# An order made from longer TensorE steps and handoffs, and the mixing as one product over 128 channels

**Profile.** How to read it: one execution, slowest core, us unless ns; L and a number is a source line. 1 busy time by engine, 2 the same in 40 slices (tenths; PEclk the granted TensorE clock), 3 DMA queues, 4 the chain that set the end, 5 groups by cost and what they waited for, 6 DMA issues and landing times.

```text
span 14990.7 us, 152204 instructions
## 1 busy us (share of the span) xinstructions
PE 7316.3 (49%) x45113; PEld 3708.6 (25%) x45113; DVE 6043.4 (40%) x17780; ACT 6782.6 (45%) x8224; POOL 6699.8 (45%) x7060
## 2 busy tenths in 40 slices
PE   3345543454534555445544455445554455534557
PEld 2222222222222222222222222222222222222234
DVE  4444334333443434443344333444334433444343
ACT  1245642455424554345533455235552355524464
POOL 4444444444444444444444444444444444444430
PEclk6667776677766776677766777667776677766677
DMA  2111111111111111111111111111111111212325
GB/s 63 52 45 36 32 41 48 43 34 35 42 48 42 34 35 45 46 41 32 37 45 46 40 32 40 43 48 37 33 40 43 48 37 32 59 61 65 98 59 163
DMA packets 453939, 712.05 MB, mean 47 GB/s; under 512 B 146576, under 2 KB 261136, under 8 KB 451472
## 3 DMA queue, kind: packets, MB, share of 16 engines
q0 software_dynamic: 225792, 462.87, 10.4%
q1 hardware_dynamic: 227312, 239.24, 5.0%
HBM read 595.58 MB, written 105.96 MB: 47 GB/s over the span
## 4 chain that ended last, share of the span: by engine, by line
another core or an unknown queue 35%; DVE 16%; issue 15%; PE 14%; ACT 13%; DVEq 6%; DMA 1%; SPq 0%; POOL 0%; ACTq 0%; POOLq 0%
ACT tanh L1705 11%; DVEq L1234 6%; PE score_ps L1873 6%; DVE pool_mem L1399 3%; DVE newton L1268 2%; PE value_ps L1902 2%; DVE rstd L1270 2%; PE side_ps L1805 1%; DVE bst L1275 1%; PE turn_ps L1774 1%; DVE y L1402 1%; DVE expoT L1468 1%; PE chain_ps L1842 1%; DVE mv L1277 1%
## 5 line engine op out<-in xcount | busy, mean ns | idle before, releaser
L1705 ACT ACTIVATE tanh<-key_rep,query 128x896 f32<-128x896 f32 (+7 forms) x6400 | 5546.4, 951 | 3956.7 <-remote 1312.8
L1215 POOL DMA_INDIRECT pool_mem<-patches_odd,pool_mem x3528 | 3349.6, 949 | 3973.1 <-DVE y L1402 2949.3
L1215 POOL DMA_INDIRECT pool_mem<-patches_even,pool_mem x3528 | 3350.0, 950 | 3884.3 <-DVE y L1402 2783.6
L1873 PE MATMUL score_ps<-tanh,score_w 128*32 128x512 f32 (+3 forms) x24320 | 3543.7, 632 | 1786.7 <-ACT tanh L1705 883.4
L1873 PEld LDWEIGHTS score_ps<-tanh,score_w 128*32 128x32 f32 x24320 | 860.1, 125 | 3895.2 <-issue 2744.8
L1902 PE MATMUL value_ps<-values,expoT 128*128 128x129 f32 (+1 forms) x5200 | 1019.8, 343 | 563.2 <-issue 372.4
L1399 DVE TENSOR_TENSOR pool_mem<-pool_mem 128x384 f32<-128x384 f32 x2352 | 1136.5, 554 | 46.3 <-issue 42.3
L1715 ACT ACTIVATE expo<-score_ps,tiny 128x896 f32<-128x896 f32 (+9 forms) x416 | 384.6, 924 | 1495.2 <-remote 771.5
L1902 PEld LDWEIGHTS value_ps<-values,expoT 128*128 128x128 f32 (+1 forms) x5200 | 882.5, 244 | 690.2 <-issue 477.8
L1402 DVE TENSOR_REDUCE y<-pool_mem 128x64 f32<-128x2304 f32 x392 | 1000.9, 2553 | 54.4 <-issue 26.0
L1774 PE MATMUL turn_ps<-ident,expo 128*128 128x128 f32 (+1 forms) x2632 | 581.0, 346 | 756.0 <-DVE expoT L1468 421.7
(11 more groups left out here) (166 smaller groups left out, 6169.6 us busy)
## 6 DMA issues: line engine op xcount, KB each, us to landing
pool_mem<-in_weight SPq DMA_DIRECT2D x64, 1024.0 KB, 8.9
pool_mem<-patches_even,pool_mem POOLq DMA_INDIRECT x3528
pool_mem<-patches_odd,pool_mem POOLq DMA_INDIRECT x3528
patches_even<-pool_mem SPq DMA_DIRECT2D x104, 256.0 KB, 2.0
patches_odd<-pool_mem SPq DMA_DIRECT2D x104, 256.0 KB
pool_mem<-in_x SPq DMA_DIRECT2D x56, 224.0 KB
x_tok<-in_x SPq DMA_DIRECT2D x192, 64.0 KB
x_d<-x SPq DMA_DIRECT2D x192, 64.0 KB
```

The lines of the kernel that those rows point to most:

```text
L1215: pool.indirect_dma_start(gathered[:, b, j * 4 * CG:(j + 1) * 4 * CG], None, patches_flat[int(odd)], bass.IndirectOffsetOnAxis(ap=index[:, ...
L1705: nc.scalar.activation(tanh[:, TANH_AT[ui][0]:TANH_AT[ui][1]], key_rep[:, lo:lo + w], ACT.Tanh, bias=query[:, col:col + 1]).then_inc(tanh_ ...
L1873: last = mm(score_ps[32 * col:32 * col + 32, ci % 2, lo:hi], score_w[:, place], tanh[:, TANH_AT[ui][0] + lo:TANH_AT[ui][0] + hi], start=pl ...
```

**Old kernel.**

- time before, median of 3 runs: 14979.0 us (14955.68 to 14982.16)
- the profiled execution's own time: 14992.53 us
- its span: 14990.7 us
- busy: PE, PE weight loads, DVE: 49%, 25%, 40%
- busy: ACT, POOL: 45%, 45%
- mean granted TensorE clock: 0.701 of full speed
- time by 8 equal stretches of 1870 us: PE busy: 843 to 922 us in the first seven, 1011 us in the last

**Computes.**

```python
xp = x @ w_in + b_in
offset, mask = ...                       # from a depthwise convolution of x
y = dcn_core(xp, offset, mask) @ w_out + b_out        # sampling, then the mixing
x = x + gamma1 * layer_norm(y, ln1_g, ln1_b)
m = gelu(x @ w_fc1 + b_fc1) @ w_fc2 + b_fc2
x = x + gamma2 * layer_norm(m, ln2_g, ln2_b)
t = tokens(x)
f, g = ln(t) @ W1[:128], ln(t) @ W1[128:]
e = exp(tanh(f[:, :, None] + g[:, None] + b1) @ w2 + b2) * earlier_tokens_only
t = t + (e / e.sum(-1)) @ ln(t)
t = t + experts(ln(t))                   # softmax over tokens, top 8, two products an expert
```

**Change tried.** The scheduler's HANDOFF is 0.3 in place of 0.1, and each assumed duration of a TensorE step is multiplied by 1.25. That changes no instruction by itself; it changes the order in which the lists hold them. The mixing holds its channels on all 128 partitions: `turn` writes both channel halves of 64 tokens to their own partitions in four pieces, and `mix` is one product in place of two accumulated products for each 64 tokens. A signal to the DMA queue's late work is sent at another step if the last image's list no longer holds the one it hung on.

```diff
-HANDOFF = 0.1
+HANDOFF = .3
+TENSOR_STRETCH = 1.25
 def lasts(engine, step):
     what = step[0]
+    if engine == "pe":
+        return TENSOR_STRETCH * tensor_lasts(step)
     if (engine, what) in LASTS:
         return LASTS[engine, what]
...
+def tensor_lasts(step):
+    what = step[0]
+    if ("pe", what) in LASTS:
+        return LASTS["pe", what]
+    tiles = chunks_of(step[1])[step[2]]
+    if what == "score":
+        return chunk_width(tiles) * .0018 + .1
     q = step[3]
...
+    return .15 * len(tiles[4 * q:4 * q + 4]) + .32 * (len(tiles[4 * q - 4:4 * q]) if q else 0) + .1
...
-        w_out = sb("w_out", [P, 2, C])
+        w_out = sb("w_out", [P, C])
...
                 elif what == "sample":
+                    if isinstance(n, int) and n == images - 1 and i == 0 and (n, ("weights", NBAND - 1)) not in lasts_["dve"]:
+                        v.sem_inc(front_over, 1)
...
-                    turn(chain_ps[:, :P], y[:, b].rearrange("p a b -> p (a b)"), P).then_inc(y_turned.sem, 1)
+                    nc.tensor.sem_inc(pe_step, 1)
+                    for half in range(2):
+                        rows_ = slice(half * SUB, (half + 1) * SUB)
+                        for s in range(2):
+                            last = mm(chain_ps[rows_, s * SUB:(s + 1) * SUB], y[rows_, b, s], ident[rows_, rows_],
+                                      is_transpose=half == 0, start=True, stop=True)
+                    last.then_inc(y_turned.sem, 1)
                 elif what == "mix":
...
-                    for s in range(r // SUB):
-                        part = slice(s * SUB, (s + 1) * SUB)
-                        for half in range(2):
-                            last = mm(chain_ps[part, :C], chainT[part, half * SUB:(half + 1) * SUB], w_out[part, half],
-                                      start=half == 0, stop=half == 1)
+                    last = mm(chain_ps[:r, :C], chainT[:, :r], w_out[:], start=True, stop=True)
                     last.then_inc(mixed.sem, 1)
```

More of the change, by code:

```diff
@@ L254, in lasts @@
         return w * .00079 + .19
-    if what == "score":
-        return w * .0018 + .1
     if what == "exp":
         return w * .00079 + .25
+    return .14 * len(tiles[4 * step[3]:4 * step[3] + 4]) + .2
+def tensor_lasts(step):
[5 more added lines that the diff above has]
+        return chunk_width(tiles) * .0018 + .1
     q = step[3]
-    turned, summed = len(tiles[4 * q:4 * q + 4]), len(tiles[4 * q - 4:4 * q]) if q else 0
-    return .15 * turned + .32 * summed + .1 if engine == "pe" else .14 * turned + .2
+    return .15 * len(tiles[4 * q:4 * q + 4]) + .32 * (len(tiles[4 * q - 4:4 * q]) if q else 0) + .1
 def due_times():
@@ L2094, in layout @@
     b_par = np.concatenate([f("L0_conv_b_off").reshape(2, -1), f("L0_conv_b_msk").reshape(2, -1)], 1)
-    w_out = f("L0_conv_w_out").reshape(2, SUB, C).transpose(1, 0, 2)
     chan = ["b_in", "dw_b", "bn_g", "bn_b", "bn_m", "bn_v"]
@@ L2110, in layout @@
         "b_par": np.repeat(b_par, SUB, 0),
-        "w_out": np.concatenate([w_out, w_out], 0),
+        "w_out": f("L0_conv_w_out"),
         "w_fc1": f("L0_conv_w_fc1"),
```

**After the run.** Change in run time: +2.6%.

The changed kernel takes 15364.01 us (median, 15326.67 to 15370.8) where the kernel before takes 14962.19 us beside it: a ratio of 1.0265, 95% interval 1.0251 to 1.0279. It is slower by some 400 us; 14,600 us had been forecast.

What follows compares the result with a forecast made beforehand. No engine was full; one engine standing before a step whose partner put another first was held to bound the kernel. 14979 - 355 (DVE's waits) - 20 (mixing) gave about 14,600 us, between 14,050 and 15,100 us.

Steps and rivals of the forecast that it cites:

- truer numbers make a better list, by a tenth of DVE's waits: Step lists: truer times let fewer steps stand before late partners, saving an estimated tenth of 3555 us, 355 us.
- five waits of DVE: DVE's five largest waits without a releasing instruction, at block-chain steps or the turned scores' copy: 3555 us, about 18 a block.
- The sign that the larger numbers are truer: Between turn and mix: 1.93 us holding one copy and two handoffs; also PE's mean granted clock of 0.70.
- the 1870 us: Image stretches of the kernel before: all said to lie alike, at some 1870 us each.
- The mixing: Turn and mix in each of 200 blocks: a gain of 0 to 40 us, with 20 us put into the sum.
- The way to the other side: DVE's list: sampling or chain pushed later, POOL's slot wait up some 290 us, about 15,270 us; slower had chance 0.24.

Runs made afterwards that it cites:

- the last kernel: The changed kernel with a factor of 1.2 in place of 1.25 on the TensorE steps, handoff 0.3 kept: 14677.83 us, 0.9824 of the kernel before.
- The run that took the depth away: The changed kernel with the scheduler's assumed gather at 1.4 us in place of 1.25, both numbers kept: 15016.51 us, 1.0034 of the kernel before.

**Why the prediction was wrong.**

**What happened.** The loss comes from the order. With the lists of the change and the old mixing, the kernel took 1.0276 of the time before. Made from both numbers, the lists let the sampling run ahead of the block chain until the two-block buffer of sampled rows is full. Then one turn frees room for two samples at once: 198 of 388 reductions of samples start within 15 us of the turn that freed their room, where none started within 67 us. Many come in pairs some 10 us apart with 60 us between pairs, in a stretch where they had come every 35 to 40 us. GpSimd's gathers run together with them: 238 unbroken runs of gathers, called bursts, of 37.1 us in place of 339 of 25.8 us. As long as gathers run, TensorE is slow to go on and what it hands to DVE or ACT often comes late, in one place 38.7 us after the product's recorded end and 5 us after the last gather. The wait for the gelu's input rose from 406.6 to 1635.4 us.

This is the main cause: an order that fills the buffer and bunches the gathers. Two runs kept nearly all of the change without it. With the scheduler told that a gather takes 1.4 us in place of 1.25, both numbers kept, the kernel took 1.0034 of the time before. With a factor of 1.2 on the TensorE steps in place of 1.25, only 9 of 388 reductions start so close behind their turn, the wait for the gelu's input is 233.1 us, and the kernel took 14677.83 us, 0.9824 of before. The wait before tanh, which rose from 1312.8 to 2333.0 us with the change, is 2821.2 us in that fastest kernel and does not tell of the loss. Of the 364 us between the profiled executions, 204 lie between first and last sample; 151 lie after the last sample, where the chain, further behind the sampling, has more left to do.

**The step that failed: truer numbers make a better list, by a tenth of DVE's waits.** The forecast took 355 us off five waits of DVE, 3555 us together, held to be waits for partners that stand too late in a list. The five fell by 692 us, twice that, and the time rose. DVE's waits without a releaser stayed at 5,631 and 5,627 us in all, and ACT's grew from 3,636 to 5,811 us. They are largely TensorE's results that come late while gathers run: outside a burst the handoff takes a median of about 0.05 us, inside one 1.7 us before and 6.8 us after, and with 2 of 18 gathers left both the held handoffs and the waits without a releaser all but vanished from the trace. No single handoff time describes that, whether 0.1 or 0.3. What the new order does to the rhythm of the gathers and to the end of the kernel was not in the sum at all: the order alone cost 2.76%, where the forecast had a gain of 2.5%.

The sign that the larger numbers are truer was misread, too. The 1.93 us between one turn and its mix were taken for a copy and two handoffs. In the kernel before TensorE stood at another step for nearly all of that time:

```profile
7500.72 1.92 PE L1873 MATMUL score_ps<-tanh,score_w 128*32 128x512 f32 x16
```

Nor were the 1870 us, which came from eight equal windows, the time of an image: the images before followed each other by 1,809 to 1,830 us. Nothing in the sum hung on that.

**What was right in it, and how near the edge it lay.** Larger numbers did help, up to a point: with the new mixing, the handoff of 0.3 alone took 0.9866 of the time before, the TensorE steps a quarter longer alone 0.9946, and 0.3 with a factor of 1.2 took 0.9824. That they helped because they are truer isn't shown; outside bursts a handoff takes less than even the old 0.1. That the forecast of 14,600 us is near the last kernel's time is luck as far as these runs tell. With 1.25 the scheduler's own time for an image rises from GpSimd's 1102.5 us (49 samples of 18 gathers of 1.25 us) to 1107.9, while with 1.2 it stays at 1102.5: by its reckoning something besides the gathers then sets the pace, and nothing holds the sampling back. That the lists are good where gathers are few was seen too: with 2 of 18 gathers the new order took 8699.67 us and the old 9085.03 us, though the new one still brought the samples in pairs.

**The mixing.** It was counted as 0 to 40 us of gain. With the old lists it cost 77 us (1.0057 of before, 1.0038 to 1.0076): the mix shrank from 8 TensorE records a block to 2, but the turn grew from 1 to 6. With the new lists its cost isn't seen: the whole change took 1.0265 of before, the order alone 1.0276, and the intervals overlap.

**The way to the other side** had been named as sampling that goes later in DVE's list, so that GpSimd waits 290 us longer, for 15,270 us. The size was near, but not the mechanism: that wait grew by 121 us only, and sampling went earlier against the chain.

**What stays open.** Pairs could not be taken away with all else in the lists left as it was; the run with the factor 1.2 differs from the change in other places of the order as well, and its sampling runs about half as far ahead. The run that took the depth away took the pairs too (1.0034 of before). So the runs do not separate three things that go together: the long bursts, the pairs, and a sampling that has to wait for the chain's turn. They do show that pairs and a waiting sampling do not slow the loop where the gathers are few.

**What to carry to other kernels.**

When the order of a kernel comes from a scheduler, look at what sets the pace in its reckoning: a few per cent on an assumed duration, here 1.25 in place of 1.2, can tip it away from the engine that set it, and a buffer that was filled evenly is then filled in gulps. Read the rhythm of the steps that free buffers, not only the sum of the waits; here POOL's wait was nearly the same in sum, but came 243 times in place of 338. Before tuning assumed handoffs, look whether the engine was at another step meanwhile, and split the measured ones by what else is running: an average hides two quite different states.

**What the runs showed of the hardware.**

TensorE's results came late while GpSimd issued indirect gathers, one every 1.25 us: with the consumer idle, a median of 6.8 us inside bursts against 0.05 us outside in the changed kernel. Handoffs to TensorE were not late: a median of 0.05 us inside bursts as well. TensorE also paused by itself: its pauses before the score products that the profile lays to no wait were 1698.8 us in the changed kernel and 2.6 us with 2 of 18 gathers left. With these few gathers the mean granted clock rose from 0.70 to 0.84 (old lists) and 0.86 (new lists), and the kernel took 9085 us in place of about 15,100 with the old lists; how much of that the clock gave can't be told. Nor can it be told from these records whether a product itself or the signal behind it is late; in the example TensorE had started over 28 later products before the result of the late one was used. The Trainium skill, Perfetto Trace Analysis, section "Tensor Engine Instruction (MATMUL, LD_WEIGHTS)", says that a matmul's end in the profile is estimated from its size; the trace agrees in so far as a product recorded as ended at 7778.05 us was used by an idle reader at 7816.76 us only, but that much can also be a late signal.

The Trainium skill, SBUF — State Buffer, section "SBUF: two separate sides", says that a compute operation can't be slowed by a DMA and that TensorE never waits for another engine there. The late handoffs (a median of 6.8 us inside bursts) do not fit a kernel in which TensorE goes undisturbed beside gathers; which path they hold up, no run here shows.
